# The causal mask of two query tiles, added by VectorE in the max pass of an attention block

**Profile.** The page is one execution under the profiler, slowest core; times in us unless marked ns, Lnnn a source line. Parts: engine busy times, 40 slices in busy tenths (PEclk is TensorE's granted clock), DMA queues, the critical chain, the costliest instruction groups (busy, mean ns, idle before and its releaser), DMA issues.

```text
span 641.5 us, 13208 instructions
## 1 busy us (share of the span) xinstructions
PE 588.2 (92%) x4282; PEld 355.1 (55%) x4322; DVE 493.0 (77%) x1015; ACT 304.8 (48%) x543; POOL 295.6 (46%) x492
## 2 busy tenths in 40 slices
PE   6277899999999999999999999999999999998694
PEld 3143356674656656674656656574656656573443
DVE  4266968987699868987699868987699868985554
ACT  1045443476235743376235753376335753377151
POOL 0126783264534654265433654255533654255223
PEclk9597999999999999999999999999999999999888
DMA  8954056403860056402860056402860057402001
GB/s 204 306 170 124 2 164 199 100 2 91 229 172 1 1 193 196 102 1 80 231 165 16 1 176 207 108 1 68 232 173 18 1 173 210 108 1 66 2 0 34
DMA packets 48096, 69.43 MB, mean 108 GB/s; under 512 B 4784, under 2 KB 44208, under 8 KB 44976
## 3 DMA queue, kind: packets, MB, share of 16 engines
q1 hardware_dynamic: 48080, 69.22, 37.7%
HBM read 39.59 MB, written 29.36 MB: 107 GB/s over the span
## 4 chain that ended last, share of the span: by engine, by line
PE 72%; DVE 10%; DMA 8%; issue 4%; ACT 2%; SPq 1%; POOL 1%; another core or an unknown queue 0%; POOLq 0%; DVEq 0%; ACTq 0%
PE ring L551 17%; PE max_bank L474 11%; PE acc L504 9%; PE ring L491 8%; PE acc L564 8%; PE ring L454 6%; DMA k_stack<-k_slots 5%; PE max_bank L476 4%; PE ring L459 2%; DVE neg_max L720 2%; PE ring L529 2%; PE ring L513 2%; DMA k_slots<-qk_parts 2%; PE ring L538 1%; DVE z L753 1%
## 5 line engine op out<-in xcount | busy, mean ns | idle before, releaser
L720 DVE TENSOR_REDUCE neg_max<-max_bank 128x1 f32<-128x384 f32 (+3 forms) x352 | 215.9, 636 | 36.2 <-PE max_bank L476 33.8
L606 ACT ACTIVATE probs<-ring 128x512 f32<-128x512 f32 x320 | 171.5, 602 | 99.5 <-PE ring L491 48.3
L841 POOL TENSOR_SCALAR_AFFINE_SELECT probs<-probs 128x256 f32<-128x256 f32 (+1 forms) x320 | 121.6, 407 | 99.1 <-ACT probs L606 99.0
L474 PE MATMUL max_bank<-k_stack,q_stack 112*128 112x384 bf16 (+3 forms) x512 | 132.3, 307 | 21.2 <-DMA k_stack<-k_slots 15.6
L871 POOL TENSOR_TENSOR hidden_lo<-hidden,hidden_hi 128x512 f16<-128x512 f32 x64 | 74.0, 1158 | 121.6 <-ACT hidden_hi L636 121.6
L476 PE MATMUL max_bank<-causal,ident_bf 128*128 128x128 bf16 x512 | 100.7, 224 | 0.0
L491 PE MATMUL ring<-q_stack,k_stack 128*128 128x128 bf16 (+3 forms) x472 | 91.2, 295 | 3.7 <-DMA q_stack<-max_parts 2.9
L625 ACT ACTIVATE gating<-ring,tanh_scale 128x512 f32<-128x512 f32 x64 | 44.0, 687 | 85.2 <-PE ring L551 85.2
L474 PEld LDWEIGHTS max_bank<-k_stack,q_stack 112*128 112x128 bf16 x512 | 50.6, 99 | 59.9 <-DVE neg_max L720 19.9
L504 PE MATMUL acc<-probs,v_ones 128*32 128x512 f32 (+3 forms) x1024 | 78.2, 437 | 1.4 <-POOL probs L841 1.0
L454 PE MATMUL ring<-x_t,wqkv 128*128 128x512 f32 x128 | 63.8, 623 | 3.7 <-DVE x_t L680 3.6
(11 more groups left out here) (89 smaller groups left out, 825.2 us busy)
## 6 DMA issues: line engine op xcount, KB each, us to landing
q_stack<-qk_scratch SPq DMA_DIRECT2D x16, 768.0 KB, 6.0
k_stack<-k_slots SPq DMA_DIRECT2D x16, 768.0 KB, 8.1
qk_scratch<-qk_parts SPq DMA_DIRECT2D x16, 384.0 KB, 5.2
k_slots<-qk_parts SPq DMA_DIRECT2D x16, 384.0 KB, 2.5
xin<-x_dram SPq DMA_DIRECT2D x9, 512.0 KB, 8.2
qk_scratch<-qk_parts SPq DMA_DIRECT2D x16, 256.0 KB, 2.8
k_slots<-qk_parts SPq DMA_DIRECT2D x16, 256.0 KB, 2.4
res<-x_dram SPq DMA_DIRECT2D x8, 512.0 KB, 3.8
```

Of the source, the lines that this page charges most:

```text
L474: pe.matmul(o, q_stack[0:MAX_ROW, 4 * g + h, P * tile:P * (tile + 1)], k_stack[0:MAX_ROW, 4 * g + h, 0:width], start=True, stop=False)
L606: rg.drained(act.activation(probs[:, g % 2, n, :], rg.bank(step)[:, :], ACT.Exp), step)
L720: dve.tensor_reduce(neg_max[:, g, first_col:first_col + 4 * (len(heads) - 1) + 1:4], max_bank[k][:, 0:width * len(heads)].rearrange("p (h ...
L841: return pool.affine_select(out=v, in_=v, compare_op=ALU.is_ge, fill=0.0, base=0, pattern=([[0, blocks]] if blocks > 1 else []) + [[1, P]] ...
```

**Starting point.**

| what | value |
|---|---|
| median of the runs | 645.5 us |
| the profiled execution, time and span | 643.29 and 641.5 us |
| TensorE matmul (PE) busy | 588.2 us (92%) |
| VectorE (DVE) busy | 493.0 us (77%) |
| ScalarE (ACT), GpSimd (POOL) busy | 304.8 and 295.6 us |
| mean granted clock of TensorE | 0.972 |

**Reference program.**

```python
q, k, v = split(x @ Wqkv + bqkv)                      # 8 batches, 512 tokens, 16 heads of 16
scores = q @ k.T / 4 + alibi - inf where j > i        # causal
x = layernorm(x + softmax(scores) @ v @ Wo + bo)
hidden = silu(x @ tern(W_up).T) * (x @ tern(W_gate).T)
x = layernorm(x + hidden @ tern(W_down).T)            # tern: weights in -1, 0, 1 times a scale
```

**Modification.** The products with the mask are left out for query tiles 2 and 3, and VectorE adds the mask there: one operation adds a mask of zeros with the diagonal block at its end to the scores in PSUM, times -1, writes the sum back to the bank and keeps the running minimum in neg_max. The wide mask is made once at the start. Tiles 0 and 1 stay as they were. The three orders of steps are laid out anew; the same steps occur in them.

```diff
+LOWEST_START = 3e38
+MASK_BY_DVE = 2
...
+        causal_wide = sb("causal_wide", [P, SEQ], BF16)
...
                         for i, h in enumerate(heads):
                             o = max_bank[k][:, width * i:width * (i + 1)]
-                            pe.matmul(o, q_stack[0:MAX_ROW, 4 * g + h, P * tile:P * (tile + 1)],
-                                      k_stack[0:MAX_ROW, 4 * g + h, 0:width], start=True, stop=False)
-                            mm = pe.matmul(o[:, width - P:width], ident_bf[:, :], causal[:, :], start=False, stop=True)
+                            mm = pe.matmul(o, q_stack[0:MAX_ROW, 4 * g + h, P * tile:P * (tile + 1)],
+                                           k_stack[0:MAX_ROW, 4 * g + h, 0:width], start=True, stop=tile >= MASK_BY_DVE)
+                            if tile < MASK_BY_DVE:
+                                mm = pe.matmul(o[:, width - P:width], ident_bf[:, :], causal[:, :], start=False, stop=True)
                         mm.then_inc(max_filled[k], 1)
...
                         first_col = 4 * heads[0] + tile
+                        if tile >= MASK_BY_DVE:
+                            dve.sem_inc(dve_passed, 1)
+                            scores = max_bank[k][:, 0:width]
+                            dve.tensor_tensor_reduce(
+                                scores, scores, causal_wide[:, SEQ - width:SEQ], -1.0, LOWEST_START, ALU.add, ALU.min,
+                                neg_max[:, g, first_col:first_col + 1]).then_inc(max_drained[k], 1)
+                            continue
                         dve.tensor_reduce(
...
+            pool.memset(causal_wide[:, :], 0.0).then_inc(pool_step, 1)
...
+            pool.affine_select(out=causal_wide[:, SEQ - P:SEQ], in_=causal_wide[:, SEQ - P:SEQ], compare_op=ALU.is_ge,
+                               fill=MASKED, base=0, pattern=[[-1, P]], channel_multiplier=1).then_inc(pool_step, 1)
```

**Outcome.** The kernel now needs 1.3% less time.

The changed kernel took 636.54 us (median of four runs, 635.78 to 637.02) against 644.81 us before in the runs beside it: a ratio of 0.9869, with a 95% interval of 0.9847 to 0.9891. The profiled execution spans 634.7 us, against 641.5 us before.

The account below looks back on a forecast made before the run. The prediction took TensorE to bound the max-pass stretch, with VectorE close behind. Of about 15 us removed, half was to survive VectorE's added work: 645.5 - 7.5, about 638 us, range 628 to 652.

Parts of the forecast that it names:

- The removal, forecast at 15 us: TensorE's stream in the max pass: 256 mask products removed at 0.06 us from start to next start, about 15 us.
- nearly all on the path: Claim that nearly all of the about 15 us leaving TensorE's stream lies on the path that sets the kernel's end.
- The added work on VectorE, forecast at 0.08 us each and 20 us in all: VectorE's maxima: handing out the running minimum 256 times at 0.08 us, about 20 us, 2.6 us a batch; mask addition nearly free.
- VectorE becomes a bound beside TensorE: Max-pass stretches: VectorE has 1.5 us spare of 22; four such stretches' worth a batch hold about as much as is added.
- The new orders have to move some takes into the later, looser part: Step orders: with VectorE also a bound, some of its takes must move to a later, looser part; no size given.
- The slow side, 655 us: Fused operation costs the full 0.17 us more, adding 44 us of VectorE work; end near 655 us; slower given 0.27.
- 15 us less an estimated half of it: Whole kernel: half of the 15 us removed from TensorE was expected to survive, 7.5 us off 645.5.

**Why the prediction was right, and by which way it came there.**

**The main cause.** The kernel became 8.3 us faster (644.81 to 636.54 us) because 256 mask products left TensorE's stream, under new orders of steps that could use the time. With the new orders the kernel took 648.33 us with all the products, 632.89 us with those of tiles 2 and 3 left out and nothing in their place, and 636.54 us with VectorE's fused operation in their place. So in these orders the removal is worth 15.3 us and the fused operation costs 3.6 us against the plain maximum, each known to about 3 us; the orders themselves cost 3.2 us as long as all the products stay. In ratios to the kernel before: 1.0050 - 0.0237 + 0.0056 = 0.9869. With the orders changed last, the same result splits otherwise, 1 - 0.0101 + 0.0140 - 0.0170: the removal gives 6.5 us, the fused operation costs 9.0 us and the orders bring 11.0 us. The three depend on each other, and neither split is the only one. What both show is that the gain needs the removal and the orders together: the mask on VectorE in the old orders took 646.99 us, the new orders with all the products 648.33 us.

**The removal, forecast at 15 us: right, in the new orders.** It was worked out from the distance of two starts, 0.06 us, and not from the recorded 0.22 us of a product, which would have made 56 us. It is not a property of the products alone, though. In the old orders, leaving out the same products, with the plain maximum, gave only 6.5 us (637.59 us, a ratio of 0.9899). TensorE then came to the two score banks earlier than VectorE had emptied them: its weight loads' waits for them rose from 19.9 to 33.0 us. The prediction's "nearly all on the path" holds only for orders that leave room for the earlier arrival.

**The added work on VectorE, forecast at 0.08 us each and 20 us in all: mis-sized, and of another kind.** The fused operation is followed by a read-out of 0.14 us, but the next VectorE instruction starts together with it, so that VectorE's stream grows by only 10 to 15 ns each, 2.6 to 3.8 us in all. In the old orders the fused operation nevertheless costs 9.0 us (646.99 us, a ratio of 1.0039, against 637.59 us, 0.9899, with the plain maximum and no mask), and 9.7 us when it is added to the kernel before with all its products (654.62 us). The rest shows in the exchange of the two score banks: TensorE's weight loads waited 48.6 us for a bank with the fused operation and 33.0 us without, 31.2 us when it was added to the kernel before and 19.9 us in that kernel itself. The traces show two ways in which it holds a bank longer. The bank is released by the read-out's end, 624 and 758 ns after the start of the operation (384 and 512 columns) where the plain maximum needed 551 and 684 ns: 0.07 us later each time. And where VectorE stood idle for a fill, the fused operation, with a semaphore step of its own ahead of it in the code, began 0.19 us after the recorded end of the fill and the plain maximum 0.04 us. How the price divides between the two was not tried. In the new orders it is 3.6 us, which the stream alone could make up. The waits agree with a smaller price there: the fused operation raised them from 18.2 us (plain maximum, no mask) to 25.4 us, where in the old orders it raised them from 33.0 to 48.6 us. In the changed kernel (us, times, longest):

```profile
PEld max_bank L477 <- DVE neg_max L727: 21.5, 51, 1.8
...
PEld max_bank L477 <- DVE neg_max L731: 3.9, 9, 0.9
```

The Trainium skill says in "VectorE: DVE Perf Modes", section "Two Vector instructions with no wait between them", that an operation that writes out its accumulator is two instructions, the main one and a read; the trace agrees, with 256 of each. In the same page of the Trainium skill, the section "The perf-mode tier table" lists both the two-input operation and the reduction at one element at a time with a PSUM operand. Here the next instruction followed the fused operation after 616 ns for 512 columns (the median where it had nothing else to wait for) and the plain reduction after 601 ns, so the fused one keeps nearly the same pace.

**"VectorE becomes a bound beside TensorE": half right.** In the feed-forward stage of a batch VectorE's idle time fell from 2.7 to 0.9 us of some 33 us, and with its 256 operations over half of the columns the kernel reached 630.51 us, a gain of some 15 us (a ratio of 0.9763). That run shortened both VectorE's stream and the time until a bank is released, and doesn't tell them apart. A full VectorE isn't the only limit, and not the one in the old orders: there, with the mask on VectorE, it kept 2.0 us idle in that stage, and still nothing was gained. What the waits point to is the exchange over two banks: TensorE fills one when VectorE has released it, VectorE takes when TensorE has filled, and each waits for the other in turn.

**"The new orders have to move some takes into the later, looser part": wrong.** 34 of the 44 maxima of a batch are taken in the feed-forward stage before and after, and the stretch from there to the last maximum takes 8.2 us in both. The new orders do not spread VectorE's work; with the same operations they halve the waits for a bank (48.6 to 25.4 us), and are worth 11 us (ratios of 1.0039 and 0.9869; 646.99 and 636.54 us). Which of their moved steps do it was not tried.

**The slow side, 655 us, and the luck in the sum.** The slow side was said to come if the fused operation put 44 us more work on VectorE. That did not happen; the same operation in the old orders gave 646.99 us, with 2.6 to 3.8 us more of it. (The 654.62 us measured with the products kept is another case, and its nearness to 655 us is chance.) The sum of the prediction, 15 us less an estimated half of it, came near 8.3 us partly by luck: one wrong term (20 us of VectorE work where there are 2.6 to 3.8) stood in for two that it did not have, the longer hold of a bank and what the new orders cost by themselves.

**What to carry to other kernels.**

Where two engines hand a small number of buffers to and fro, price a new instruction by three numbers: the distance from its start to the next start, the time from its start to the release of the buffer, and the time from the buffer's filling to its start. A recorded duration gives none of them by itself. And test a change of operations and a change of their order apart and together: here the first alone gave +0.4%, the second alone +0.5%, and both -1.3%.

**What the runs showed of the hardware.**

A fused add and minimum over a PSUM bank, written back to it, runs at nearly the pace of a plain maximum (616 against 601 ns for 512 columns, from start to next start, medians where the next instruction had nothing else to wait for). Its read-out of 0.14 us overlaps the next VectorE instruction, another fused operation too (at 258.60 us both start), and the semaphore that it raises comes 0.07 us later after the start than that of the plain reduction. Where VectorE stood idle for the fill of the bank, the fused operation, with a semaphore step ahead of it, began 0.19 us after the recorded end of the fill, and the plain maximum 0.04 us.
